# The expert gates of a routed layer: largest values taken from logits, and the softmax division moved behind the picks

### What is the reference?

```python
def _L1_ffn_ref(x, gate_w, gate_b, weight1, weight2):
    ...
    logits = jnp.einsum('bsd,ed->bse', x, gate_w) + gate_b
    probs = jax.nn.softmax(logits, axis=1)
    vals, idx = jax.lax.top_k(probs.transpose(0, 2, 1), K)
    topv = vals.transpose(0, 2, 1)
    topi = idx.transpose(0, 2, 1)
    ...
    pooled = jnp.einsum('bked,bke->bed', gathered, topv)
    ...
    h = jax.nn.gelu(jnp.einsum('ebd,edh->ebh', h, weight1), approximate=False)
    ...
    weighted = jnp.einsum('beo,bke->bkeo', out, topv).reshape(Bn, K * E, O)
    outputs = jnp.zeros((Bn, Sn, O), dtype=x.dtype)
    outputs = outputs.at[jnp.arange(Bn)[:, None], flat_idx].add(weighted)
    return outputs
...
t = t + _L1_ffn_ref(_ln_t(t), L1_ffn_gate_w, L1_ffn_gate_b, L1_ffn_weight1, L1_ffn_weight2)
```

### Which lines change?

Both functions become one block, `gates_experts`, which takes over the banks of the logits for the pooling. The short last chunk of tokens is computed first. The eight largest are sought in the logits; the first of them, negated, serves as the peak, so the peak reductions in `gates` and the transpose, the reduction and the product of `experts` are gone. The exponential is taken of the 64 candidates of each row first and then, in three instructions, of `gate` itself. The multiplication of all probabilities by the reciprocal is gone; the reciprocal is applied to the pooled values and, through `own_over`, to the expert's outcome. All four copies into `taken` are VectorE's, the two halves of the picks are interleaved with their transposes, the number of idle products goes from 11 to 6, and 16 instead of 12 residual tiles are turned ahead of the picks. The logits' code in the middle of the new TensorE stream is that of `gates`, in the new order of chunks.

```diff
-def gates(nc, d, res):
+def gates_experts(nc, d, res):
...
+        gate = sb("c_gate", [128, HALVES, QCOLS + HTAIL])
...
+        pool_bank = ps_l[0]
         ps_pool = pool_bank[:, 0:W]
+        ps_h = ps_l[1][:, 0:EG].rearrange("p (b e) -> p b e", b=IMAGES)
...
+        ORDER = (NCH - 1, *range(NCH - 1))
+        HALF_IN = HT // 4 + 1
+
-        TURNS = (12, 14, 16, 18)
+        TURNS = (16, 18, 20, 22)
...
+            pool.memset(gate[0:(QUARTERS - 1) * EG, :, QCOLS:], -1e30).then_inc(rest_set, 1)
...
-            dve.tensor_reduce(peak[:], peaks[:], AX.X, ALU.max).then_inc(v, 1)
-            dve.wait_ge(r_mm, 1)
-            dve.tensor_reduce(low[:], ps_peaks.rearrange("o (q r) -> o r q", q=QUARTERS), AX.X, ALU.max, negate=True).then_inc(v, 1)
-            dve.wait_ge(v, 2)
-            dve.tensor_copy(low_rep[:], low[:, None, :].broadcast_to([1, QUARTERS, EG])).then_inc(v, 1)
-            dve.wait_ge(r_mm, 2)
-            dve.tensor_copy(npeak[:], ps_low).then_inc(v, 1)
-
-            dve.wait_ge(r_mm, 3)
-            dve.tensor_reduce(total[:], ps_norm, AX.X, ALU.add).then_inc(v, 1)
-            dve.wait_ge(v, 5)
-            dve.reciprocal(over[:], total[:]).then_inc(v, 1)
-            dve.wait_ge(v, 6)
-            dve.tensor_scalar(gate[:], gate[:], over[:], None, ALU.mult).then_inc(v, 1)
-
-            dve.wait_ge(v, 7)
-            for h in range(HALVES):
-                dve.max(best[:, h], gate[:, h]).then_inc(best_in, 1)
+            for j, k in enumerate(ORDER):
+                n = min(512, N - 512 * k)
+                dve.wait_ge(u_mm, j + 1)
+                if j >= 2:
+                    dve.wait_ge(l_mm, j - 1)
+                dve.tensor_copy(u_cm[j % 2][:, 0:n], banks[j % 4][0:W, 0:n]).then_inc(u_ev, 1)
+
+
+            dve.wait_ge(rest_set, 1)
+            dve.wait_ge(l_ev, HALF_IN)
+            dve.max(best[:, 0], gate[:, 0]).then_inc(best_in, 1)
+            dve.wait_ge(l_ev, NCH)
+            dve.max(best[:, 1], gate[:, 1]).then_inc(best_in, 1)
             dve.wait_ge(best_in, 2)
             for q in range(0, QUARTERS, 2):
                 dve.tensor_copy(cand[:, :, q, :], best[quarter(q)]).then_inc(cand_in, 1)
             dve.wait_ge(cand_in, QUARTERS)
             flat = lambda m: m[:].rearrange("r h q k -> r (h q k)")
-            dve.max(top[:], flat(cand)).then_inc(v, 1)
-            dve.wait_ge(v, 8)
-            dve.match_replace(flat(rest), top[:], flat(cand), 0.0).then_inc(rest_done, 1)
+            dve.max(top[:], flat(cand)).then_inc(top_in, 1)
+            dve.wait_ge(top_in, 1)
+
+            for q in range(0, QUARTERS, 2):
+                dve.tensor_scalar(npeak[quarter(q)], top[:, 0:1], -1.0, None, ALU.mult).then_inc(npeak_in, 1)
+
+            dve.wait_ge(e_cand_in, 1)
+            dve.max(e_top[:], flat(e_cand)).then_inc(e_top_in, 1)
+            dve.wait_ge(e_top_in, 1)
+            dve.match_replace(flat(rest), e_top[:], flat(e_cand), 0.0).then_inc(rest_done, 1)
             dve.wait_ge(rest_done, 1)
-            dve.tensor_tensor(chosen[:], cand[:], rest[:], ALU.subtract).then_inc(chosen_done, 1)
+            dve.tensor_tensor(chosen[:], e_cand[:], rest[:], ALU.subtract).then_inc(chosen_done, 1)
             dve.wait_ge(chosen_done, 1)
-            for q in range(0, QUARTERS, 2):
+            for q in range(QUARTERS):
                 dve.tensor_copy(taken[quarter(q)], chosen[:, :, q, :]).then_inc(taken_in, 1)
             dve.wait_ge(taken_in, QUARTERS)
 
-            for h in range(HALVES):
+            by_token = lambda m, h: m[:, h, 0:QCOLS].rearrange("r (p t) -> r p t", t=HT)
+
+            def left(h):
+                dve.wait_ge(e_done, 2 + h)
                 dve.match_replace(other[:, h], taken[:, h], gate[:, h], 0.0).then_inc(left_out, 1)
+
+            def picks(h):
+                dve.wait_ge(left_out, h + 1)
+                dve.tensor_tensor(pick[:, h, 0:QCOLS].rearrange("r (t p) -> r p t", t=HT), by_token(gate, h), by_token(other, h),
+                                  ALU.subtract).then_inc(picked, 1)
+
+            def tokens_first(h, count):
+                dve.wait_ge(picked, count)
+                dve.transpose(pick_t[:, h * HT:(h + 1) * HT, :].rearrange("p t r -> p (t r)"), pick[:, h, 0:QCOLS]).then_inc(turned, 1)
+
+            left(0)
+            picks(0)
+            left(1)
+            tokens_first(0, 1)
             dve.wait_ge(left_out, 2)
             dve.tensor_tensor(pick[LASTQ, :, QCOLS:], gate[LASTQ, :, QCOLS:], other[LASTQ, :, QCOLS:], ALU.subtract).then_inc(picked, 1)
-            by_token = lambda m, h: m[:, h, 0:QCOLS].rearrange("r (p t) -> r p t", t=HT)
-            for h in range(HALVES):
-                dve.tensor_tensor(pick[:, h, 0:QCOLS].rearrange("r (t p) -> r p t", t=HT), by_token(gate, h), by_token(other, h),
-                                  ALU.subtract).then_inc(picked, 1)
-
-            dve.wait_ge(picked, 1)
+            picks(1)
+            dve.wait_ge(picked, 2)
             dve.transpose(tail_t[LASTQ].rearrange("p h r -> p (h r)"), pick[LASTQ, :, QCOLS:]).then_inc(turned, 1)
-            for h in range(HALVES):
-                dve.wait_ge(picked, 2 + h)
-                dve.transpose(pick_t[:, h * HT:(h + 1) * HT, :].rearrange("p t r -> p (t r)"), pick[:, h, 0:QCOLS]).then_inc(turned, 1)
+            tokens_first(1, 3)
+
+            dve.wait_ge(r_mm, 1)
+            dve.tensor_reduce(total[:], ps_norm, AX.X, ALU.add).then_inc(over_in, 1)
+            dve.wait_ge(over_in, 1)
+            dve.reciprocal(over[:], total[:]).then_inc(over_in, 1)
+            dve.wait_ge(over_in, 2)
+            dve.tensor_scalar(own_over[:], own, over[:], None, ALU.mult).then_inc(over_in, 1)
 
             dve.wait_ge(pool_mm, 1)
             for b in range(IMAGES):
-                dve.tensor_copy(fourths[:, b], ps_pool[:, None, b * C:(b + 1) * C].broadcast_to([128, LANES, C])).then_inc(pool_ev, 1)
+                dve.tensor_scalar(fourths[:, b], ps_pool[:, None, b * C:(b + 1) * C].broadcast_to([128, LANES, C]), over[:], None, ALU.mult).then_inc(pool_ev, 1)
             for b in range(IMAGES):
                 dve.wait_ge(lanes_mm, IMAGES)
                 dve.tensor_tensor(pooled[:, b], ps_lanes[:, b, b * E:(b + 1) * E], own_lane, ALU.mult).then_inc(pooled_done, 1)
@@ -1666,8 +1610,9 @@
             dve.wait_ge(o_ev, 1)
             dve.tensor_reduce(o_row[:], o_each[:].rearrange("p e c -> p c e"), AX.X, ALU.add).then_inc(o_ev, 1)
             dve.wait_ge(o_ev, 2)
+            dve.wait_ge(over_in, 3)
             dve.tensor_tensor(o_own[:], o_row[:, None, :].broadcast_to([128, IMAGES, C]),
-                              own[:, :, None].broadcast_to([128, IMAGES, C]), ALU.mult).then_inc(own_done, 1)
+                              own_over[:, :, None].broadcast_to([128, IMAGES, C]), ALU.mult).then_inc(own_done, 1)
...
-            act.wait_ge(const_set, 1)
-            act.wait_ge(v, 4)
-            act.activation(gate[:, :, 0:QCOLS], gate[:, :, 0:QCOLS], ACT.Exp, bias=npeak[:], accum_out=norm[:, 0:1]).then_inc(a, 1)
-            act.activation(gate[LASTQ, :, QCOLS:], gate[LASTQ, :, QCOLS:], ACT.Exp, bias=npeak[LASTQ], accum_out=norm[LASTQ, 1:2]).then_inc(a, 1)
-            act.preload_act_table_set(GELU_SET)
+            act.preload_act_table_set(EXP_LN_SET)
+            for j, k in enumerate(ORDER):
+                act.wait_ge(l_mm, j + 1)
+                if k < NCH - 1:
+                    half, t0 = divmod(4 * k, HT)
+                    act.activation(gate[:, half, 0:QCOLS].rearrange("r (p t) -> r t p", t=HT)[:, t0:t0 + 4, :],
+                                   ps_l[j % 2][:, 0:4 * QTOK].rearrange("r (t p) -> r t p", t=4), ACT.Identity, bias=gate_b).then_inc(l_ev, 1)
+                else:
+                    act.activation(gate[LASTQ, :, QCOLS:], ps_l[j % 2][LASTQ, 0:TAIL].rearrange("r (h n) -> r h n", h=HALVES),
+                                   ACT.Identity, bias=gate_b[LASTQ]).then_inc(l_ev, 1)
+
             act.wait_ge(best_in, 2)
             for q in range(1, QUARTERS, 2):
                 act.copy(cand[:, :, q, :], best[quarter(q)]).then_inc(cand_in, 1)
-            act.wait_ge(chosen_done, 1)
+            act.wait_ge(top_in, 1)
             for q in range(1, QUARTERS, 2):
-                act.copy(taken[quarter(q)], chosen[:, :, q, :]).then_inc(taken_in, 1)
-            act.wait_ge(turned, 1)
+                act.activation(npeak[quarter(q)], top[:, 0:1], ACT.Copy, scale=-1.0).then_inc(npeak_in, 1)
+            act.wait_ge(npeak_in, QUARTERS)
+            act.activation(e_cand[:].rearrange("r h q k -> r (h q k)"), cand[:].rearrange("r h q k -> r (h q k)"), ACT.Exp,
+                           bias=npeak[0:EG]).then_inc(e_cand_in, 1)
+
+            act.wait_ge(const_set, 1)
+            act.activation(gate[LASTQ, :, QCOLS:], gate[LASTQ, :, QCOLS:], ACT.Exp, bias=npeak[LASTQ], accum_out=norm[LASTQ, 2:3]).then_inc(e_done, 1)
+            for h in range(HALVES):
```

(116 more changed lines are left out.)

### What does the profiler show before the change?

How to read it: one execution, slowest core, us unless ns; L and a number is a source line. 1 busy time by engine, 2 the same in 40 slices (tenths; PEclk the granted TensorE clock), 3 DMA queues, 4 the chain that set the end, 5 groups by cost and what they waited for, 6 DMA issues and landing times. The chain is left out here.

```text
span 478.7 us, 8562 instructions; the slowest of 8 cores (473.2 to 478.7 us)
## 1 busy us (share of the span) xinstructions
PE 415.5 (87%) x3474; PEld 178.3 (37%) x3474; DVE 348.0 (73%) x421; ACT 333.1 (70%) x561; POOL 58.5 (12%) x61
## 2 busy tenths in 40 slices
PE   0599999979758898889999999998999999787695
PEld 0378777843412222222323332332233333222353
DVE  2575768845912541455699999999999999998562
ACT  2329769663658998999999888886989897212511
POOL 0575443210361000000000000000000000000000
PEclk9999999958969999999999999999999999999767
DMA  6000000000020000000000000000000000000001
GB/s 171 0 0 3 2 1 1 1 1 0 1 52 1 1 1 0 4 0 3 2 2 1 3 1 1 1 1 1 2 1 1 1 1 1 1 0 0 2 2 70
DMA packets 1890, 4.11 MB, mean 9 GB/s; under 512 B 553, under 2 KB 985, under 8 KB 1850
## 3 DMA queue, kind: packets, MB, share of 16 engines
q1 hardware_dynamic: 1306, 2.89, 2.1%
q10 hardware_dynamic: 544, 0.66, 0.5%
HBM read 2.06 MB, written 0.84 MB: 6 GB/s over the span
## 5 line engine op out<-in xcount | busy, mean ns | idle before, releaser
L1266 DVE SCALAR_TENSOR_TENSOR b_wid<-b_prob 128x3136 f16<-128x3136 f32 (+1 forms) x50 | 168.2, 3417 | 3.6 <-ACT b_prob L1183 3.6
L1183 ACT ACTIVATE b_prob<-b_psum 128x784 f32<-128x784 f32 (+1 forms) x200 | 152.6, 827 | 22.9 <-PE b_psum L1004 11.7
L1083 PE MATMUL b_psum<-b_prob,b_u_sc 128*32 128x384 f32 (+3 forms) x800 | 86.2, 506 | 1.8 <-ACT b_y_out L1214 1.1
L1004 PE MATMUL b_psum<-right,left 99*128 99x392 f16 (+1 forms) x400 | 85.2, 332 | 1.5 <-ACT b_prob L1183 1.3
L1173 ACT ACTIVATE b_wid<-b_psum 128x1088 f32<-128x1088 f32 (+12 forms) x72 | 73.1, 1026 | 7.9 <-PE b_psum L1013 7.3
L1013 PE MATMUL b_psum<-right,left 96*128 96x512 f16 (+8 forms) x188 | 48.1, 363 | 15.8 <-ACT b_wid L1173 9.7
L1004 PEld LDWEIGHTS b_psum<-right,left 99*128 99x128 f16 (+1 forms) x400 | 30.4, 98 | 81.0 <-ACT b_prob L1183 65.5
L927 DVE TENSOR_TENSOR b_e_sum<-b_wid,b_e_sum 128x1344 f32<-128x1344 f32 (+12 forms) x16 | 17.6, 1120 | 27.5 <-ACT b_wid L1173 27.4
L1528 POOL MEMSET gate<- 96x64 f32 x1 | 0.1, 148 | 296.3 <-POOLq L839 296.3
L927 DVE TENSOR_TENSOR b_prob<-b_wid,b_prob 128x1344 f32<-128x1344 f32 (+12 forms) x16 | 17.6, 1119 | 25.7 <-ACT b_wid L1173 25.6
L1013 PEld LDWEIGHTS b_psum<-right,left 96*128 96x128 f16 (+1 forms) x188 | 13.2, 99 | 59.8 <-ACT b_wid L1173 41.8
(11 more groups left out here) (279 smaller groups left out, 468.2 us busy)
## 6 DMA issues: line engine op xcount, KB each, us to landing
a_x_cm<-x SPq DMA_DIRECT2D x1, 784.0 KB, 7.5
right<-left SPq DMA_DIRECT2D x3, 196.0 KB, 3.3
w_sb<-w SPq DMA_DIRECT2D x2, 256.0 KB
out<-d_o_all SPq DMA_DIRECT2D x1, 512.0 KB, 2.7
pack<-c_pack ACTq DMA_DIRECT2D x1, 374.0 KB, 9.3
out<-d_o_all SPq DMA_DIRECT2D x1, 288.0 KB, 3.0
b_col_dram<-b_row_sb SPq DMA_DIRECT2D x14, 1.5 KB
pack<-c_pack ACTq DMA_DIRECT2D x1, 131.0 KB, 7.3
```

The costliest lines, as they stand in the source:

```text
L1004: end = pe.matmul(out[:, a, :], left[i][0:rows, t * 128:t * 128 + m], right[i][0:rows, n0 + a * h:n0 + (a + 1) * h], start=True, stop=True)
L1083: end = pe.matmul(y_banks[q * C:(q + 1) * C, k, 0:w], u_sc[0:m, i, t, :], group_columns(prob[n % P_BUFS][0:m], q, k), start=t == 0, stop=F ...
L1183: act.activation(prob[n % P_BUFS][0:m, c * GR:(c + 1) * GR].rearrange("p (a n) -> p a n", a=2), bank_of(JOB["p", n, c])[0:m, :, 0:CH], ACT ...
L1266: dve.scalar_tensor_tensor(wid[n % W_BUFS][0:m, 0:N], p, PSCALE * C1 / C2, p, ALU.add, ALU.mult, accum_out=w_sum[0:m, n:n + 1]).then_inc(w ...
```

### How long did it take before?

| what | value |
| --- | --- |
| time, median of 3 | 480.66 us |
| lowest, highest | 480.17, 508.34 us |
| the profiled execution's own time | 480.54 us |
| its span, on the slowest core (core 7) | 478.7 us |
| spans of the 8 cores | 473.2 to 478.7 us |
| busy share of PE, DVE, ACT, POOL | 87%, 73%, 70%, 12% |

### Faster or slower?

Run time went down by 0.62%.

| what | before | after |
| --- | --- | --- |
| time, median of 8 runs each | 481.11 us | 478.09 us |
| profiled execution's own time | 480.54 us | 478.53 us |
| its span, on the slowest core | 478.7 us (core 7) | 476.7 us (core 5) |
| spans of the 8 cores | 473.2 to 478.7 us | 469.0 to 476.7 us |

The ratio of the runs after to those before is 0.9938, 95% interval 0.9914 to 0.9962: 3.0 us less, a gain, but well under half of the 7.7 us of the sum. One of the eight runs before, 508.34 us, was in a slow state in which the cores of a die run longer at a lower clock; it is left out of the ratio, and the median of the other seven is 480.66 us.

What follows compares the result with a forecast made beforehand. The prediction took one chain in the last 36.5 us, logits to output, as the bound, not any engine's throughput. Pooling ending 7.7 us earlier gave 480.66 - 7.7 = 472.9; with the clock risk 473.5 us, between 470.8 and 477.0.

Steps and rivals of the forecast that it cites:

- the 7.7 us of the sum: Gain forecast from the pooling ending near 457.4 us instead of 465.14, subtracted from the kernel's 480.66 us.
- The wait for the peak goes: Between last full logits (448.63 us) and search (455.24): 6.6 us of peak, exponential, sum and scaling removed.
- The new chain from the search to the last transposed pick: VectorE's selection: 7.2 us before, plus 1.05 and 0.4, less 0.55, gives 8.1 from about 448.7, so 456.8.
- The pooling ends at 457.4 us: Pooling on TensorE: first half done by 456.8, the second then takes half of 1.03; end 457.4 instead of 465.14.
- the 0.52 of the sum: Second half of the pooling, behind the last transposed pick, put at half of 1.03 us.
- a fall in the waits behind that: Short TensorE waits from 454 to 457: clock falls, expert and scatter lose 2 to 4 us; weighed at a third.
- the way that the prediction called the strongest to end slower: Half clock early and to the end: 6.8 us of products behind the pooling double, pooling 2 us late; 481.7 us.
- TensorE's lateness of 1.6 us at the pooling: Before, TensorE reached the pooling at 464.11 against 462.46, its clock at half from near 449.3 to near 463.
- Behind the pooling little changes: Expert and output after the pooling stay nearly as before, so 480.66 less 7.7 gives 472.9 us.
- the 472.9 of the sum: Whole kernel's time, 480.66 less 7.7 us, before anything is added for a clock fall.
- the forecast of 473.5: Whole kernel's predicted time: 472.9 us raised for the clock fall weighed at a third.

### Why was the prediction wrong?

The main cause: TensorE's granted clock falls to half (1.2 of 2.4 GHz) in or soon after its waits for VectorE's picks, and in the profiled execution it was at half while the expert ran on seven of the eight cores. That took back about 4 us. With products that nothing reads put into those waits, and nothing else changed, the kernel took 473.59 us instead of 478.09: 4.5 us less by the medians, 3.8 by the ratios to the kernel before, which took 480.6 to 480.7. With 11 such products, all ahead of the pooling, it took 475.34 us, and four of the eight cores still lost the clock in the expert; with 6 more in the 1.4 us wait between the two halves of the pooling none lost it before the expert was through.

1. *The wait for the peak goes.* Right. The search for the eight largest had started 6.6 us behind the last full logits; now it starts 0.03 us behind them.

2. *The new chain from the search to the last transposed pick, put at 8.1 us.* Right: it took 8.28 us on the slowest core (449.21 to 457.49). The negation measured 0.42 us, the small exponential 0.35, both near the estimates.

3. *The pooling ends at 457.4 us.* Nearly right at full clock. On cores that still had it the second half of the pooling took 0.77 us instead of the 0.52 of the sum, and the last full logits began at 448.69 us instead of 448.15, since with the short chunk first a full one comes last; so the search, put at 448.7, began at 449.21. On the slowest core the same half took 1.22 us at half clock, and the pooling ended at 458.76.

4. *The clock: TensorE holds it until about 453, and a fall in the waits behind that is one chance in three and costs 2 to 4 us.* This is the step that failed, in its chance and in its price. In the profiled execution the clock fell on all eight cores: on five of them 12 to 13 us behind the core's first copy of the gates, during the picks (455.3 us on the slowest core), and on three 17 us behind it, in the first products behind the pooling. Only one of the eight, which fell early, had it back before the expert. The price was too low: on the slowest core the work from the pooling's end to the end of the kernel took 17.94 us against 13.56 before, 4.4 us more, of which 3.6 lie in the expert (7.95 against 4.36 us); and some 0.5 us were lost in the pooling ahead of it. A product of the expert's second layer that had taken 1.07 us took 2.02. The chance was weighed once, for the kernel, but the time is that of the slowest of eight cores: with the change three cores took 34.2 to 34.3 us from their first copy to their end and the others 30.0 to 33.2; without any products that nothing reads all eight took 34.2, and the time was 477.65 us, no longer. What happened is nearest to the way that the prediction called the strongest to end slower, half clock to the end for 481.7 us; there the price was too high, since the scatter did not double (0.78 us for a group of its products against 0.53) and the pooling was not late.

5. *TensorE's lateness of 1.6 us at the pooling goes with the change.* It did go, but it was no merit of the new order. In the kernel before TensorE worked at half clock from 453.5 us on without a pause, and that, not VectorE's picks, ended last ahead of the pooling. With products put into the old kernel's waits its clock stayed full too, the lateness went, and it took 478.17 us, no longer than the change's 478.09. With the waits of both filled, the change is worth 4.3 to 4.6 us.

6. *Behind the pooling little changes.* Right as to the work: with the clock held it took 13.6 us against 13.56. What changed is at which clock it runs. Before, TensorE was at half clock during the picks, which made it 1.6 us late, and had the full clock back at 463 us, one microsecond ahead of the pooling. The change turned this round: full clock during most of the picks, half clock on the chain that sets the end.

With the clock held, 473.59 us is 0.7 above the 472.9 of the sum, so the rest of the sum was nearly right. That it lies beside the forecast of 473.5 is luck: the forecast had a part for the fall in it, and by its own figures a third of 2 to 4 us would have made it 473.6 to 474.2.

The Trainium skill, "TensorE: Matmul & The Clock Gate", section "What's actually happening", says of the clock that "the default state is throttled, and activity releases the throttle", and that the watch over activity runs free and does not start anew with the kernel. That falls at different moments on different cores of one execution fits the second; as to the first, on the slowest core of the changed kernel TensorE was busy 10.61 of 11.30 us behind the fall and the clock stayed at half, and here the measurement decides.

What stays open: in the fully filled kernel the clock still fell behind the expert, near 465.3 us on the slowest core, at the end of the scatter, and near 463 on five others, at its beginning; what holding it there too would give was not tried. Why a core's clock fell at one moment and not at another is not settled either, only that the filled waits made the difference.

### What carries over to other kernels?

When a change shortens another engine's chain, look at the granted clock of TensorE in the windows ahead of and behind the place, and ask where the half clock will lie afterwards: here it made TensorE 1.6 us late ahead of the pooling before, and cost 4.4 us on the chain of TensorE products behind it afterwards. Look at the last waits before that chain, not only at the first: with 11 products that nothing reads ahead of the pooling half of the cores stayed slow, and with 6 more in a wait of 1.4 us none did. Whether as many in the earlier waits alone would do the same was not tried. And price such a risk for the slowest of all cores, not for one core.

### What did the hardware show that was not expected?

A busy TensorE did not get its clock back. On the slowest core of the changed kernel it was busy 10.61 of 11.30 us, from 457.5 to 468.8, at a granted clock of 0.50 all the way:

```profile
457.50:468.80 11.30, 10.61 (x60) 7.17 (x60) 3.22 (x10) 0.28 (x1) 0.00 (x0) 0.50 0.00 0
```

In the same execution core 6 fell to half near 451.6 us and was back at full by 455.0, and needed 30.0 us from its first copy to its end, against 34.2 on the slowest. The prediction had a dense chain at half clock from its beginning to its end only as its strongest way to end slower, and counted on a loss of 2 to 4 us.
